# Second message-passing layer: exponentiated weights and column numbers in PSUM, source distances in SBUF

## The edit

In the loop of the second layer:

- ScalarE writes the exponentiated weights twice, first to a new PSUM tile `ps_w`, then to their columns of `msg` in SBUF as before. VectorE's `values` reads the PSUM copy. TensorE waits for the second copy (`w_kept`) ahead of `sums`.
- The column numbers 1 to 128 are copied once, ahead of the loop, into free columns of two PSUM tiles of the message sums, in two halves of 64 each. `one_hot` compares with them there, and no longer with `iota` in SBUF.
- The distances of the sources are written to an SBUF tile `off` and read from there. They were in the PSUM tile `ps_off`, which is gone.

```diff
@@ -1315,7 +1315,8 @@
             att = sb4("att", [P, 2, QUAD * HEADS])
             attc = sb4("attc", [P, 2, QUAD * HEADS])
             msg = sb4("msg", [P, QUADS, QUAD, MSG])
-            ps_off = ps4("ps_off", [P, QUAD * P])
+            off = sb4("src_off", [P, QUAD * P])
+            ps_w = ps4("ps_weights", [P, QUAD, HEADS])
             ps_kv = ps4("ps_kv", [P, 2, 2 * D])
             ps_q = [ps4(f"ps_q{k}", [P, QUAD, D]) for k in range(2)]
             ps_m = [[ps4(f"ps_m{k}{g}", [P, 2, 256]) for g in range(2)] for k in range(2)]
@@ -1328,6 +1329,7 @@
             prod_done, clip_done, w_ready, msg_ready, sum_done, acc_done = (
                 per_quad("prod_done"), per_quad("clip_done"), per_quad("w_ready"), per_quad("msg_ready"),
                 per_quad("sum_done"), per_quad("acc_done"))
+            w_kept = sem("w_kept")
             att_done = sem("att_done")
             tile_added = sem("tile_added")
             low_in, hot_low_ready, fill_done, filled = (
@@ -1391,9 +1393,10 @@
 
                 def one_hot(i, u):
 
-                    nc.vector.tensor_tensor(hot[:, u, :, :],
-                                            iota[:, 1:P + 1].unsqueeze(1).to_broadcast([P, QUAD, P]),
-                                            src_t[:, columns(i, u)].unsqueeze(2).to_broadcast([P, QUAD, P]),
+                    in_halves = lambda t: t.rearrange("p k (g c) -> p k g c", g=2)
+                    nc.vector.tensor_tensor(in_halves(hot[:, u, :, :]),
+                                            ps_m[u % 2][0][:, :, MSG:MSG + P // 2].unsqueeze(1).to_broadcast([P, QUAD, 2, P // 2]),
+                                            src_t[:, columns(i, u)].unsqueeze(2).unsqueeze(3).to_broadcast([P, QUAD, 2, P // 2]),
                                             ALU.is_equal).then_inc(hot_ready[u], 1)
 
                 def hots_of_low(i):
@@ -1432,7 +1435,7 @@
                     nc.vector.tensor_tensor(
                         msg[:, u, :, 0:D].rearrange("p t (h c) -> p t h c", c=HD),
                         rows[:, u, :, D:2 * D].rearrange("p t (h c) -> p t h c", c=HD),
-                        msg[:, u, :, D:MSG].unsqueeze(3).to_broadcast([P, QUAD, HEADS, HD]),
+                        ps_w[:, :, :].unsqueeze(3).to_broadcast([P, QUAD, HEADS, HD]),
                         ALU.mult).then_inc(msg_ready[u], 1)
 
                 def add_sums(i, u, k, b):
@@ -1478,6 +1481,9 @@
 
                 nc.vector.tensor_scalar(minus_lane[:, :], lane[:, :], -1.0, -1.0, ALU.mult, ALU.add).then_inc(lane_set, 1)
                 then(nc.vector.tensor_scalar(lanes[:, :], iota[:, 0:WINDOWS], float(P), lane[:, :], ALU.mult, ALU.add))
+                for n in range(2):
+                    last = nc.vector.tensor_copy(ps_m[n][0][:, :, MSG:MSG + P // 2], iota[:, 1:P + 1].rearrange("p (g c) -> p g c", g=2))
+                then(last)
                 v.wait_ge(low_in, 16)
                 for w in range(WINDOWS):
                     last = nc.vector.tensor_scalar(hot_low[:, w, :], from_low, lanes[:, w:w + 1], None, ALU.is_equal)
@@ -1524,7 +1530,7 @@
                         act.wait_ge(hotT_ready[u - 1], i + 1)
                     elif not (isinstance(i, int) and i == 0):
                         act.wait_ge(hotT_ready[QUADS - 1], i)
-                    nc.scalar.activation(ps_off[:, :], from_src[u % 2], ACT.Abs, bias=minus_lane[:, :]).then_inc(off_made, 1)
+                    nc.scalar.activation(off[:, :], from_src[u % 2], ACT.Abs, bias=minus_lane[:, :]).then_inc(off_made, 1)
 
                 def hot_of_src(i, u):
 
@@ -1533,7 +1539,7 @@
                         act.wait_ge(q_ready[u - 2], i + 1)
                     elif not (isinstance(i, int) and i == 0):
                         act.wait_ge(q_ready[u + 2], i)
-                    nc.scalar.activation(hotT[:, u % 2, :, :], ps_off[:, :].rearrange("p (k d) -> p k d", k=QUAD), ACT.Relu,
+                    nc.scalar.activation(hotT[:, u % 2, :, :], off[:, :].rearrange("p (k d) -> p k d", k=QUAD), ACT.Relu,
                                          bias=1.0, scale=-1.0).then_inc(hotT_ready[u], 1)
 
                 load_low(act, 0)
@@ -1558,8 +1564,9 @@
                         act.wait_ge(clip_done[u], i + 1)
 
                         act.wait_ge(acc_done[u], i + 1)
-                        nc.scalar.activation(msg[:, u, :, D:MSG], attc[:, u % 2, :].rearrange("p (t h) -> p t h", h=HEADS),
-                                             ACT.Exp, scale=0.25).then_inc(w_ready[u], 1)
+                        clipped = attc[:, u % 2, :].rearrange("p (t h) -> p t h", h=HEADS)
+                        nc.scalar.activation(ps_w[:, :, :], clipped, ACT.Exp, scale=0.25).then_inc(w_ready[u], 1)
+                        nc.scalar.activation(msg[:, u, :, D:MSG], clipped, ACT.Exp, scale=0.25).then_inc(w_kept, 1)
                         distance(i if u < 1 else i + 1, (u + 3) % QUADS)
                         if u < QUADS - 1:
                             set_idx(i + 1, u)
@@ -1584,6 +1591,7 @@
 
                     pe.wait_ge(hot_ready[u], i + 1)
                     pe.wait_ge(msg_ready[u], i + 2)
+                    pe.wait_ge(w_kept, i * QUADS + u + 1)
 
                     pe.wait_ge(acc_done[(u - 2) % QUADS], i + 2 if u >= 2 else i + 1)
                     for k in range(QUAD):
```

## What the kernel has to compute

```python
h = relu(layernorm(x))
src = h[rows]; tgt = h[cols]
q = (src @ Wq.T + bq).reshape(-1, 8, 16)
k = (tgt @ Wk.T + bk).reshape(-1, 8, 16)
v = (tgt @ Wv.T + bv).reshape(-1, 8, 16)
att = einsum('ehd,ehd->eh', q, k) / sqrt(16)
exp_att = exp(clip(att, -10, 10))
att_sum = segment_sum(exp_att, rows, num_segments=6250)
att_norm = exp_att / (att_sum[rows] + 1e-08)
weighted_v = (att_norm[..., None] * v).reshape(-1, 128)
out = segment_sum(weighted_v, rows, num_segments=6250) + h
out = layernorm(out) * gamma + beta
```

## Baseline

| | |
|---|---|
| median of 3 runs | 2952.78 us |
| lowest, highest | 2935.78, 2954.59 us |
| profiled execution, its own time | 2963.43 us |
| its span | 2961.4 us |
| mean granted TensorE clock | 0.795 |
| busy: TensorE matmul / VectorE / ScalarE / GpSimd | 62% / 63% / 43% / 53% |

### Profiler output for the unedited kernel

One profiled execution on the slowest core, in us unless ns is written; L12 is line 12 of the kernel. 1 busy time (PEld: TensorE's weight loads), 2 busy tenths in 40 slices (PEclk: granted clock), 3 DMA queues, 4 the chain that ended last, 5 costly groups with the idle time before them and its releaser, 6 DMA issues. The chain is left out here.

```text
span 2961.4 us, 44101 instructions
## 1 busy us (share of the span) xinstructions
PE 1844.3 (62%) x10257; PEld 1455.9 (49%) x10258; DVE 1863.6 (63%) x5055; ACT 1278.5 (43%) x3362; POOL 1555.7 (53%) x1619
## 2 busy tenths in 40 slices
PE   5323336766667676666786767767676666766662
PEld 5323334444444344344454656666665555655652
DVE  9857785554456655455674666666566666666667
ACT  8523345655556565465563323323232232323233
POOL 0255656665656565556544555555555554555544
PEclk7766667887777787778898888888887888888886
DMA  3211111111111111111117444444444444444443
GB/s 104 62 41 40 43 33 43 42 45 36 41 36 43 37 44 38 37 41 43 39 59 192 124 125 128 129 117 122 129 124 119 118 119 119 126 124 129 124 119 63
DMA packets 234146, 244.08 MB, mean 82 GB/s; under 512 B 32925, under 2 KB 195229, under 8 KB 233989
## 3 DMA queue, kind: packets, MB, share of 16 engines
q0 software_dynamic: 61136, 147.00, 17.9%
q1 hardware_dynamic: 142357, 81.55, 10.7%
q10 hardware_dynamic: 30624, 15.21, 2.2%
HBM read 225.01 MB, written 18.62 MB: 82 GB/s over the span
## 5 line engine op out<-in xcount | busy, mean ns | idle before, releaser
L303 POOL DMA_INDIRECT rows<-y_tab,idx x832 | 794.2, 955 | 613.4 <-issue 304.0
L1380 POOL DMA_INDIRECT x<-kv_tab,kv_idx x672 | 682.1, 1015 | 640.6 <-DVE msg L1432 420.7
L1603 PE MATMUL ps_kv<-kv_s,hot_low 128*128 x1362 | 418.5, 453 | 163.3 <-DVE hot_low L1404 89.1
L872 PE MATMUL ps_sort<-sort_hi,sort_v 128*128 128x496 f16 x1662 | 420.6, 405 | 134.1 <-issue 129.4
L780 ACT ACTIVATE sort_v<-sort_t,staged,minus 128x128 f16<-128x128 f16 x914 | 360.7, 480 | 314.2 <-remote 271.0
L619 DVE TENSOR_SCALAR sort_v<-iota_h,staged 128x128 f16<-128x128 f16 x748 | 244.1, 326 | 355.9 <-remote 306.2
L1590 PE MATMUL ps_m<-msg,x 128*128 128x136 f32 x1792 | 291.7, 312 | 241.4 <-DVE msg L1432 205.0
L830 PE MATMUL ps_sum<-rows,hot 128*128 128x128 f32 x1664 | 278.5, 320 | 253.4 <-DVE hot L468 110.1
L1414 DVE TENSOR_TENSOR by_tile<-ps_q,x 128x512 f32<-128x512 f32 x224 | 154.5, 690 | 398.8 <-remote 247.0
L1603 PEld LDWEIGHTS ps_kv<-kv_s,hot_low 128*128 128x128 f32 x1362 | 292.1, 229 | 216.0 <-issue 176.3
L830 PEld LDWEIGHTS ps_sum<-rows,hot 128*128 128x128 f32 x1664 | 255.7, 232 | 274.1 <-DVE hot L468 143.1
(11 more groups left out here) (291 smaller groups left out, 2056.3 us busy)
## 6 DMA issues: line engine op xcount, KB each, us to landing
weights<-tile_tab SPq DMA_DIRECT2D x114, 256.0 KB
x<-tile_tab SPq DMA_DIRECT2D x113, 256.0 KB
weights<-tile_tab ACTq DMA_DIRECT2D x58, 256.0 KB
rows<-y_tab,idx POOLq DMA_INDIRECT x832
x<-kv_tab,kv_idx POOLq DMA_INDIRECT x672
kv_tab<-kv_s SPq DMA_DIRECT2D x12, 512.0 KB
x<-x_in SPq DMA_DIRECT2D x1, 3328.0 KB, 12.9
out<-x SPq DMA_DIRECT2D x12, 256.0 KB
```

What stands on the lines that cost most here:

```text
L303: pool.indirect_dma_start(out=rows[:, k * SPAN + n, :], out_offset=None, in_=y_tab, in_offset=bass.IndirectOffsetOnAxis(ap=idx[:, k, n:n + ...
L872: last = nc.tensor.matmul(ps[:, 0:w], values[:, k % 2, m, :], sort_hi[:, k % 2, m, 0:w], start=False, stop=False)
L1380: pool.indirect_dma_start(out=rows[:, u, k, :], out_offset=None, in_=kv_tab, in_offset=bass.IndirectOffsetOnAxis(ap=idx[:, u, k:k + 1], ax ...
L1603: last = nc.tensor.matmul(ps_kv[:, k % 2, :], hot_low[:, w, k * P:(k + 1) * P], kv_s[:, ds(low + w, 1), :], start=w == 0, stop=w == WINDOW ...
```

## Measured

The kernel now needs 2.1% more time.

The changed kernel took 3006.12 us (median of 8 runs, 3002.07 to 3015.17). The kernel before took 2945.85 us in 8 runs (2935.78 to 2954.59). The ratio is 1.021, with a 95% interval of 1.0188 to 1.0232: slower by some 60 us.

A forecast was written before the change was run, and what follows sets the result against it. The prediction took a ring from messages through sums, fill and expand to products to bound the loop. Its terms summed to 2 to 5 us slower, inside the runs' spread, so it forecast no change, 2953 us, range 2928 to 2978 us.

The forecast's parts named there:

- the gathers might get faster: GpSimd's gathers, mean 1018 ns, may come faster if SBUF reads held them up; gives nothing back, as GpSimd idles 548.7 us.
- a sum of 2 to 5 us: All terms together in the second layer's loop: 2 to 5 us slower, inside the spread of the runs.
- The other side of the forecast: VectorE's two operations each shrink by 80 ns, a quad by up to 0.16 us: about 2917 us; over 1% faster 0.20.
- VectorE's two operations: Message and one-hot, 686 and 685 ns: reading PSUM and SBUF, each would cost 5 ns more, about 2 us in all.
- the loop at 1260 us: Second layer's loop: some 1260 us, about 56 passes of four quads, one quad near 5.8 us.
- three quarters: Share of the second layer's loop in which VectorE was taken to be busy; no engine fills it.
- The ring: Second layer's loop: messages to sums to fill to expand to products set its end; VectorE's work lies on it partly.
- TensorE's wait for messages: In the second layer's loop TensorE waits 186.2 us for messages, 40 times, about once a pass.
- ordinary waiting for expanded q: VectorE's idle time ahead of its products, 361.0 us of 1150, taken as waiting for the expanded q.
- the 95 ns that were assumed: ScalarE's `Relu`, now reading SBUF, takes 95 ns more than 596; absorbed by 450.8 us of idle time ahead of it.
- TensorE's extra wait: TensorE's wait for the second exponential: perhaps 50 ns once a pass, 3 us in all.

## Review

### Why the prediction was wrong

**The main cause, as far as the runs show it.** While GpSimd sends out its gathers in long trains, TensorE's completion signals reach VectorE late, and VectorE stands still although the recorded matmuls are over. After the change these late signals fell on `add_sums`: its waits that no recorded matmul explains went from 17.7 to 110.3 us in a stretch of 1150 us, VectorE's idle time from 2.13 to 2.35 us a quad, and the time rose by 2.1% (interval 1.9% to 2.3%). The late signals go with the gathers. When the third gather of each quad was made to wait until the first two had landed, those waits of `add_sums` were gone (none in the kernel before with this pause, 0.9 us of idle time in all in the changed one), and the same change went from costing 60 us to gaining 39.9 us (2924.56 to 2884.67 us). What the change itself did to the gathers is that they became shorter, 960 ns where they took 1018. That this is what made the late signals more costly is argued from the order of the table below, and is not shown by itself.

**The unpaused kernels side by side.**

The last two columns are VectorE's waits for signals of TensorE that no recorded matmul explains, in us.

| what is moved | gather, ns | time against the kernel before | ahead of `add_sums` | ahead of the products |
|---|---|---|---|---|
| nothing | 1018 | 1 | 17.7 | 232.2 |
| distances | 1020 | 0.9982 (0.9951 to 1.0014) | 12.4 | 231.3 |
| weights and distances | 995 | 1.0102 (1.0066 to 1.0138) | 54.0 | 195.9 |
| column numbers, own bank, and distances | 971 | 1.0144 (1.0089 to 1.0198) | 111.6 | 150.3 |
| column numbers, in the sums' tiles | 971 | 1.0161 (1.0113 to 1.0208) | 174.9 | 106.8 |
| all three (the change) | 960 | 1.021 (1.0188 to 1.0232) | 110.3 | 154.7 |
| all three, TensorE's waits folded into one | 958 | 1.0253 (1.0204 to 1.0301) | 162.4 | 120.4 |

The shorter the gathers, the longer the kernel. The two waits together grew much less than the first alone, from 249.9 us before to 265.0 us in the changed kernel and 281.7 us with the column numbers alone; with weights and distances they stayed at 249.9 us although that kernel was 1% slower. So it seems to matter where in VectorE's order a late signal is waited for, and not only how long the waits are in all; no run tried that by itself. Moving the column numbers alone cost 1.6% with the one-hot at 683 ns where it took 685, so VectorE's own time has no part in it.

**The step that failed.** The prediction saw that the gathers might get faster, and priced that at nothing, since GpSimd idled 548.7 us of 1150. The idle time says only that the gathers are seldom waited for. It does not say that what they do is harmless to others: TensorE's signals were late during their trains. The term was 0 in a sum of 2 to 5 us, and the loss of 60 us came with the two moved operands that shortened the gathers. The other side of the forecast, a gain to 2917 us, rested on VectorE's two operations becoming 80 ns shorter each; they became 2 and 4 ns shorter. A gain through shorter gathers showed only where the gathers were waited for, in the kernels with the pause.

**Two readings beside it.** The prediction put the loop at 1260 us. Its 224 quads of 5.84 us (1150 us over 197 quads) make some 1300 us, and the last message began at 2903 us, not before 2860. VectorE was busy for 731 of the 1150 us, under two thirds, not three quarters. Neither changes the outcome.

**The ring.** The prediction had the loop's length set by a ring: messages, sums, the low nodes' rows, expanded q, products, and messages again. It named TensorE's wait for messages (186.2 us, once a pass) as the place where the ring is closed. After the change that wait is 121.8 us in a slower kernel, and the time went into waits for TensorE. The "remote" share of VectorE's wait ahead of the products, 232.2 of 361.0 us, was the sign that was passed over. It was read as ordinary waiting for expanded q, but no recorded matmul ended just then. In the trace the matmuls concerned had ended 1.5 to 8.9 us earlier, and their semaphore was counted up late, in 56 waits of this stretch.

**What held.** VectorE's two operations kept their length: 683 and 682 ns against 685 and 686. The Trainium skill's page "VectorE: DVE Perf Modes", in its section on the TRN2 errata, gives an fp32 `tensor_tensor` add of N elements N + 151 cycles at 0.96 GHz, 691 ns at 512 elements. The trace's 690 ns for the products agrees, and the two others lie 1% under it. The distances cost nothing: moved alone, the kernel stood at 0.9982 of its time (0.9951 to 1.0014), and the `Relu` took 33 ns more, not the 95 ns that were assumed. TensorE's extra wait was priced at 3 us; with it taken out of the changed kernel again, the time was no better (1.0253 of the kernel before, where the change took 1.021).

**Why the gathers got shorter.** Between 1700 and 2800 us most gathers take 0.95 us in any kernel; 20% of them take over 1.1 us in the kernel before, 6% with all three parts moved. The Trainium skill's page "SBUF — State Buffer", in the section "SBUF: two separate sides", says that VectorE and GpSimd share one pair of SBUF ports under an exclusive lock, and that a VectorE operation with two SBUF inputs takes it too, but only against a GpSimd operation that reads SBUF. The gathers read their row numbers (`kv_idx`) from SBUF. The gathers' means over the loop's stretch agree with it: 1018 ns with two such operations a quad, 971 with the one-hot's operand in PSUM, 995 with the messages' there, 960 with both. The same page, in the section "Who interferes with whom", says that TensorE has ports of its own and waits for nobody. The late signals do not contradict this, since no run here shows at which point TensorE or its signals are held.

**What stays open.** By what path a train of gathers delays TensorE's signals was not found; no view names it. That long trains and late signals go together is well borne out. Let a train be gathers with less than 2.5 us between them. During a train of at most four and the 2.6 us behind it, VectorE waited for late signals hardly at all (0.0 us each in 5 trains before, 0.03 us in 15 after); in trains of five to eight 4.2 and 4.0 us each, in longer ones 5.2 us each in 42 before and 6.4 us each in 31 after. With the pause, which cuts the trains into fours, no signal that VectorE waited for ahead of the products was late by over 2.5 us.

That the gathers' pace decides how late the signals are is less sure. Their pace was not changed alone, and among the 42 long trains of the kernel before, those with longer gathers did not have the shorter waits (correlation -0.02). Every kernel with shorter gathers also had VectorE reading more from PSUM. Against a cost of those reads by themselves speak the kernels with the pause, where the column numbers in PSUM cost nothing (2919.4 us beside 2924.56), though a small one could hide there behind the waits for rows. The kernels with the pause and the one with a bank of its own ran on another chip than the other parts, where the kernel before took 2892.42 us and not 2936.76; each was held against the kernel before on its own chip, but no profile of the kernel before was taken on the second one. In the part with the weights, the second exponential and the moved operand were not tried apart.

### What to carry to other kernels

Before taking contention away from an engine that is idle half the time, ask what its faster work will run into: here gathers 58 ns shorter went with a kernel 60 us slower. A wait whose releaser the profile cannot name, ahead of the operation that closes the ring, is to be settled before any sum is made: compare the recorded end of the work with the time of its signal. And try a change together with the spacing of the transfers; here the same edit cost 2.1% with the gathers in trains of up to twelve and gained 1.4% (2884.67 against 2924.56 us) with a pause in them. The pause alone cost 1.2%; only both together were faster than the kernel before, by 0.5% (0.9914 to 0.9978).

### What the runs showed of the hardware

- TensorE's signals can come long after its recorded matmuls, and then in a bunch: one at 2318.64 us for sums recorded from 2304.59 to 2305.76, and four more within 0.34 us. In the kernels before and after, such waits of VectorE fell on trains of five to twelve gathers, 4.0 to 6.4 us a train, and hardly any on trains of at most four (at most 0.03 us a train).
- A `Relu` of 128x512 fp32 took 596 ns from PSUM and 629 ns from SBUF on ScalarE; a VectorE `tensor_tensor` of that size took 681 to 690 ns wherever its operands lay.
- A gather of 128 rows of 1 KB mostly took 0.95 us of GpSimd. In the kernel before, where two operations of VectorE a quad read two SBUF operands, the mean was 1018 ns and the longest 1.58 us; in the changed kernel with the pause 946 ns and 1.18 us. With a pause that waits for two gathers to land, the next one started 2.4 to 4.3 us after the second had been issued in full, in most cases 2.4 to 2.6 us.
